# Batch-norm statistics of the first layer: narrow products on TensorE, group statistics over 128 partitions

## The chip, the cores and the metric

One Trainium2 chip, all 8 cores, one launch. The time is the device time in microseconds of the slowest core. A run of the kernel is repeated and the median is given.

## The reference, cut to what matters

The network has four layers over x [32, 192, 64, 64]; each is `x + layer(group_norm(x))`. Only the first layer, a convolution block, is touched here:

```
h = gn(x)                           # 32 groups of 6 channels, each image by itself, eps 1e-5
h = relu(h)
y = conv_general_dilated(h, dw_w, rhs_dilation=(2, 2), padding=((2, 2), (2, 2)), feature_group_count=192)   # 3x3, depthwise
z = einsum('nchw,oc->nohw', y, pw_w)                             # 192 -> 192
zhat = (z - mean(z, axis=(0, 2, 3))) * rsqrt(var(z, axis=(0, 2, 3)) + 1e-5)
x = x + (zhat * gamma + beta)
```

The batch norm needs the mean and the variance of `z` over all 32 images. They follow from the mean of `y` and the products of its channels with each other (the Gram matrix). Every core computes these for the whole batch (there is no communication), and afterwards the output of its own four images.

## The kernel before

`convolution_layer` has a main loop for the statistics and a second part for the core's own images. The batch is taken as 16 pairs of images, and each pair as 16 chunks of 12 channels: 256 steps `s`. For a step the array `patches` [128 partitions, 2 images, 12 channels, 64 columns] is loaded by one DMA of SyncE into one of seven buffers. The 128 partitions hold four members of the dilated image's rows and columns (so that a depthwise 3x3 becomes one product with a 128 x 64 matrix, `toeplitz`), and some values lie twice, or outside with -1e18, so that Relu makes them 0.

What happens to a step:

- VectorE, `see(s)` (L412): bn_stats over partitions 0 to 63, once for each image and group of 6 channels (four a step), and aggregation (L417). It runs four steps ahead.
- GpSimd and TensorE, once for a double `d` of two steps: GpSimd makes squares and sums (L242, L244), TensorE mixes the partitions by one product with `mean_mix` (L332, `mix(d)`), VectorE copies the result out of PSUM (L424, L425, `copy_mixed(d)`), GpSimd makes variance, power -0.5 (L257) and shift (L259), signalled by `scaled`.
- ScalarE (L273): four instructions Relu(scale * x + shift), in place, signalled by `normalised`.
- TensorE, `convolution(s)` (L302): for each channel and image a product of 128 x 64 weights with 64 columns. Image 0 goes to the PSUM partitions 0 to 63, image 1 to 64 to 127. An fp32 product is two passes in the trace, so a step has 48 of them.
- VectorE (L446) and ScalarE (L279) copy half of the result each into `y` [128, 64, 193] (the last column is 1), written with a stride of 193.
- TensorE, `gram(s)` (L319, L323, L324), for the pair of images before: it adds up the products of `y` with itself, four of the 64 positions in each step: first `[a b]` against `[b c 1]`, 128 weights columns and 129 moving ones, then `a` against `a` and `c` against `[c 1]`, of 64 weights columns each. `sum_pair` (L435) adds the bank to SBUF once for each pair of images.

The queues are in the order of the program. TensorE: convolution(s), gram(s), and in odd steps mix((s + 3) / 2). VectorE: in even steps copy_mixed, then see(s + 4), then the copy L446 of step s. ScalarE: Relu of s + 1, then the copy L279 of s. The first 16 steps have no Gram work; behind the last convolution come 16 more Gram steps. SyncE loads step s + 7 when the convolution of s is done.

## Time and profile before

| | |
|---|---|
| time, median of 3 runs | 2764.45 us (2758.4 to 2816.14) |
| the profiled execution | 2759.8 us; its span on the slowest core, 4, is 2758.0 us |
| other cores | 2739.5 to 2756.0 us |
| granted TensorE clock, mean | 0.90 on all cores |
| TensorE busy | 2143.0 us, 78% of the span |
| VectorE busy | 2097.5 us, 76% |
| ScalarE busy | 1627.4 us, 59% |
| GpSimd busy | 399.2 us, 14% |
| DMA | 379.80 MB, 138 GB/s over the span |

These shares are means over four layers with different limits. In the first layer's main loop, about a third of the span, they are far higher, and it has to be read by itself.

### The profile page before, as it was taken

What the parts mean: (1) busy time and instruction counts of PE and PEld (TensorE: products, weight loads), DVE (VectorE), ACT (ScalarE), POOL (GpSimd) and SP (SyncE); (2) the same over time, 40 slices, a digit from 0 to 9 for tenths busy, and PEclk for the clock granted to TensorE, in tenths of its full rate; (3) what the DMA queues carried; (4) which work ended last, traced back from release to release, by engine and by line L of the source; (5) the groups of instructions that cost most, each with busy time, mean ns of one, the idle gap of its engine ahead of it and who ended that gap; (6) DMA issues with size and microseconds to landing.
All of it is one profiled execution on the core that took longest, in us unless ns stands there. A gap on an engine that the chain in (4) does not pass through costs nothing. (4 is left out here: it accounts for less than half of the span.)

```text
span 2758.0 us, 62269 instructions; the slowest of 8 cores (2739.5 to 2758.0 us)
## 1 busy us (share of the span) xinstructions
PE 2143.0 (78%) x25996; PEld 1548.9 (56%) x25996; DVE 2097.5 (76%) x4388; ACT 1627.4 (59%) x2493; POOL 399.2 (14%) x915
## 2 busy tenths in 40 slices
PE   3899999999999997769886553627676637777988
PEld 3799999999999653667664211212211212366766
DVE  5899989999888356544744999998999997554553
ACT  4999999999999121253222656655666664343431
POOL 2444444444443000000000000000000000000000
PEclk9999999999999998889997877868887878898999
DMA  8777777777775432500624000030212126530234
GB/s 276 233 241 237 237 233 241 237 237 238 231 237 174 145 141 83 175 1 12 232 92 148 0 31 34 27 111 16 80 54 76 57 102 201 189 105 1 81 103 160
DMA packets 117160, 379.80 MB, mean 138 GB/s; under 512 B 10256, under 2 KB 23184, under 8 KB 114064
## 3 DMA queue, kind: packets, MB, share of 16 engines
q1 hardware_dynamic: 109968, 363.24, 39.8%
q10 hardware_dynamic: 6912, 12.59, 1.2%
q8 instruction: 205, 3.36, 0.5%
q14 instruction: 75, 0.61, 0.1%
HBM read 312.44 MB, written 63.36 MB: 136 GB/s over the span
## 5 line engine op out<-in xcount | busy, mean ns | idle before, releaser
L273 ACT ACTIVATE stat_patches<-stat_patches,stat_shift,stat_rstd 128x384 f32<-128x384 f32 x1024 | 635.2, 692 | 85.0 <-POOL stat_shift L259 84.6
L412 DVE BATCH_NORM_STATS2 stat_raw<-stat_patches 64x6 f32<-64x384 f32 x1024 | 489.7, 536 | 24.1 <-DMA stat_patches<-patches 24.0
L302 PE MATMUL stat_conv_ps<-stat_patches,held 128*64 128x64 f32 x12288 | 416.0, 225 | 10.4 <-issue 5.6
L302 PEld LDWEIGHTS stat_conv_ps<-stat_patches,held 128*64 128x64 f32 x12288 | 386.2, 139 | 16.0 <-issue 6.7
L319 PE MATMUL stat_gram_ps<-stat_y 128*128 128x129 f32 x2048 | 296.7, 287 | 0.0
L319 PEld LDWEIGHTS stat_gram_ps<-stat_y 128*128 128x128 f32 x2048 | 247.8, 191 | 17.4
L1437 ACT ACTIVATE wkv_own<-wkv_gap,wkv_col 128x512 f32<-128x512 f32 x96 | 69.2, 721 | 264.7 <-DVE wkv_gap L1680 259.3
L279 ACT ACTIVATE stat_y<-stat_conv_ps 128x384 f32<-128x384 f32 x256 | 217.5, 850 | 7.2 <-PE stat_conv_ps L302 6.9
L446 DVE COPY stat_y<-stat_conv_ps 128x384 f32<-128x384 f32 x256 | 210.8, 824 | 7.3 <-PE stat_conv_ps L302 7.3
L1702 DVE TENSOR_TENSOR_SCAN wkv_past<-wkv_own,wkv_past,wkv_gap 128x512 f32<-128x512 f32 x168 | 214.7, 1278 | 0.0
L257 POOL TENSOR_TENSOR stat_rstd<-stat_var,stat_half 128x8 f32<-128x8 f32 x128 | 212.9, 1663 | 10.7
L324 PE MATMUL stat_gram_ps<-stat_y 128*64 128x65 f32 x2048 | 173.9, 228 | 0.0
L323 PE MATMUL stat_gram_ps<-stat_y 128*64 128x64 f32 x2048 | 173.6, 228 | 0.0
L323 PEld LDWEIGHTS stat_gram_ps<-stat_y 128*64 128x64 f32 x2048 | 138.4, 137 | 31.1
L1559 PE MATMUL wkv_job_ps<-held,wkv_wk 128*128 128x512 f32 x96 | 63.9, 753 | 104.2 <-ACT wkv_kvg L1457 47.4
L1559 PE MATMUL wkv_job_ps<-held,wkv_wr 128*128 128x512 f32 x96 | 62.9, 743 | 98.7 <-ACT wkv_kvg L1457 74.9
L324 PEld LDWEIGHTS stat_gram_ps<-stat_y 128*64 128x64 f32 x2048 | 138.4, 137 | 0.0
L1674 DVE TENSOR_TENSOR_SCAN wkv_top<-wkv_col,wkv_top,wkv_kvg 128x512 f32<-128x512 f32 x96 | 123.3, 1285 | 5.4 <-ACT wkv_kvg L1429 5.1
L1708 DVE SCALAR_TENSOR_TENSOR wkv_ratio<-wkv_past,wkv_col,wkv_own 128x1024 f32<-128x1024 f32 x96 | 123.1, 1282 | 1.9
L978 PE MATMUL f_back_vec_ps<-f_planes,f_conv 128*128 128x512 f32 x192 | 104.9, 659 | 24.7 <-DVE f_again L1166 22.3
L1559 PE MATMUL wkv_job_ps<-held,wkv_wv 128*128 128x512 f32 x96 | 66.7, 783 | 69.7 <-ACT wkv_kvg L1429 69.7
L74 POOL TENSOR_TENSOR f_gn_rstd<-f_gn_var,f_gn_half 128x3 f32<-128x3 f32 x4 | 3.4, 848 | 784.2 <-DVE f_gn_sq L87 784.2
(271 smaller groups left out, 4340.7 us busy)
## 6 DMA issues: line engine op xcount, KB each, us to landing
stat_patches<-patches SPq DMA_DIRECT2D x256, 768.0 KB, 4.7
f_again<-after SPq DMA_DIRECT2D x24, 768.0 KB, 5.5
held<-after SPq DMA_DIRECT2D x20, 768.0 KB, 8.9
after<-wkv_h ACTq DMA_DIRECT2D x48, 256.0 KB, 2.0
wkv_h_again<-after SPq DMA_DIRECT2D x16, 768.0 KB, 6.1
after<-f_again SPq DMA_DIRECT2D x12, 768.0 KB, 5.7
out<-f_again SPq DMA_DIRECT2D x12, 768.0 KB, 5.2
held<-L_toeplitz SPq DMA_DIRECT2D x1, 6144.0 KB, 24.4
```

What stands on the lines that cost most here:

```text
L257: pool.tensor_tensor(rstd[:, d % 2, :], var[:, :], half[:, :], ALU.pow).then_inc(scale_steps, 1)
L273: ins = act.activation(at, at, ACT.Relu, bias=shift[:, n // 2 % 2, k:k + 1], scale=rstd[:, n // 2 % 2, k:k + 1])
L279: act.activation(to, of, ACT.Copy).then_inc(read_act, 1)
L302: ins = pe.matmul(conv_ps[64 * image:64 * image + 64, b % BANKS, PATCHES * c:PATCHES * (c + 1)], toeplitz[:, CHUNK * (s % CHUNKS) + GROUP ...
L319: ins = pe.matmul(bank[:, 0:2 * B3 + 1], here[:, n, 0:2 * B3], here[:, n, B3:CH + 1], start=(n == 0), stop=(n == PATCHES - 1), skip_group_ ...
L323: pe.matmul(bank[0:64, CORNER:CORNER + B3], a, a, start=False, stop=(n == PATCHES - 1), skip_group_check=True)
L324: ins = pe.matmul(bank[64:128, CORNER:CORNER + B3 + 1], c, here[:, n, 2 * B3:CH + 1], start=False, stop=(n == PATCHES - 1), skip_group_che ...
L412: ins = dve.bn_stats(raw[:, s % 2, image * JOBS + g, :], patches[0:64, s % BUFFERS, image, GROUP * g:GROUP * (g + 1), :].rearrange("p c n ...
L446: dve.tensor_copy(to, of).then_inc(read_dve, 1)
L1559: pe.matmul(bank, w[:, BLOCK[t, t], :], of(t), start=True, stop=False)
L1674: dve.tensor_tensor_scan(flip(d, top[:, d, BODY[d]]), col[:, MINUS_DECAY, t:t + 1].to_broadcast([P, T]), flip(d, k[:, c * T:(c + 1) * T]), ...
L1702: dve.tensor_tensor_scan(flip(d, past[:, d, which, :]), flip(d, own[:, u % 3, which, SHIFTED[d]]), flip(d, gap[:, u % 2, :]), past[:, d, w ...
```

## The change

The main loop of the first layer is rearranged.

- TensorE has products of 64 weights columns only. Each `[a b]` product becomes one for `a` and one for `b`, with the same 129 moving columns, to the lower and upper half of the bank's partitions. The mix product becomes twelve (four for the means, eight for the moments), each to one half of the partitions, with 8 or 4 moving columns.
- The statistics are taken over all 128 partitions, each with half of the elements: `patches` has 17 instead of 16 columns for each of its four parities (816 instead of 768 KB a step), and bn_stats reads every second one from the third on, 192 elements instead of 384. Its raw output (mean and sum of squares of even and odd elements) goes to the mix directly; VectorE has no aggregation, GpSimd only squares the means.
- Relu(x - mean) takes the place of Relu(rstd * x + shift), and rstd is applied where the convolution's result is copied out of PSUM. Three of the four Relu of a step stay with ScalarE; the fourth goes to VectorE, with a semaphore of its own (`last_normalised`) which only the second half of a convolution waits for.
- ScalarE's Relu waits for the mean (`copied`); the copies out of PSUM wait for `scaled`. rstd and the negated mean have three buffers.
- VectorE's order: see(s + 4), then copy_mixed in even steps, then the centring of s + 1, then the copy of s.

```diff
+        patches = sb("patches", [P, BUFFERS, IMAGES, CHUNK, PARITIES * COLUMN])      # 4 * 17
+        def job(s, image, g):
+            return patches[:, s % BUFFERS, image, GROUP * g:GROUP * (g + 1), :].rearrange("p c (a n) -> p (c a) n", n=COLUMN)
+        def centring(s, image, g):
+            k = (s % 2 * IMAGES + image) * JOBS + g
+            return job(s, image, g)[:, :, 0:COLUMN - 1], minus_mean[:, s // 2 % SCALES, k:k + 1]
...
# GpSimd
-                pool.wait_ge(aggregated, 2 * d + 2)
-                pool.wait_ge(mixed, d)
-                pool.tensor_tensor(sq[0:64, :], mv[0:64, d % 2, :, 0], mv[0:64, d % 2, :, 0], ALU.mult).then_inc(scale_steps, 1)
-                pool.tensor_tensor(mv[0:64, d % 2, :, 1], mv[0:64, d % 2, :, 1], sq[0:64, :], ALU.add).then_inc(squared, 1)
+                pool.wait_ge(seen, 2 * d + 2)
+                means = raw[:, d % 2, :, 1::3]
+                pool.tensor_tensor(squares[:, d % 2, :, :], means, means, ALU.mult).then_inc(squared, 1)
...
-                pool.tensor_tensor(rstd[:, d % 2, :], var[:, :], half[:, :], ALU.pow).then_inc(scale_steps, 1)
-                pool.tensor_tensor(shift[:, d % 2, :], minus_mean[:, :], rstd[:, d % 2, :], ALU.mult).then_inc(scaled, 1)
+                pool.tensor_tensor(rstd[:, d % SCALES, :], var[:, :], half[:, 0:2 * JOBS], ALU.pow).then_inc(scaled, 1)
...
# ScalarE
-                    act.wait_ge(scaled, n // 2 + 1)
-                            ins = act.activation(at, at, ACT.Relu, bias=shift[...], scale=rstd[...])
+                    act.wait_ge(copied, n // 2 + 1)
+                    for image, g in ACT_CENTRES:                                      # (0, 0), (1, 0), (0, 1)
+                        at, offset = centring(n, image, g)
+                        ins = act.activation(at, at, ACT.Relu, bias=offset)
-                    act.activation(to, of, ACT.Copy).then_inc(read_act, 1)
+                    act.wait_ge(scaled, s // 2 + 1)
+                    act.activation(to, of, ACT.Copy, scale=by).then_inc(read_act, 1)
...
# TensorE
+                    if j == 1:
+                        pe.wait_ge(last_normalised, s + 1)
...
-                    ins = pe.matmul(bank[:, 0:2 * B3 + 1], here[:, n, 0:2 * B3], here[:, n, B3:CH + 1], ...)
+                    for part in (slice(0, B3), slice(B3, 2 * B3)):
+                        pe.matmul(bank[part, 0:2 * B3 + 1], here[:, n, part], here[:, n, B3:CH + 1], ...)
...
-                pe.matmul(mix_ps[:, 0:4 * SETS], mean_mix[:, :], mv[:, d % 2, :, :], start=True, stop=True).then_inc(mixed, 1)
+                for half_of in range(2):
+                    for part in (slice(0, 64), slice(64, 128)):
+                        pe.matmul(mix_ps[part, MEANS], mean_mix[:, 0, part], sums[:, :, 1 + 3 * half_of], ...)
+                terms = [(0, squared_means[:, :, 0]), (0, squared_means[:, :, 1]), (1, sums[:, :, 2]), (1, sums[:, :, 5])]
+                for n, (w, term) in enumerate(terms):
+                    for image, part in enumerate((slice(0, 64), slice(64, 128))):
+                        ins = pe.matmul(mix_ps[part, MOMENTS], mean_mix[:, w, part], term..., ...)
...
# VectorE
-                        ins = dve.bn_stats(raw[:, s % 2, ...], patches[0:64, s % BUFFERS, image, ...])
+                        ins = dve.bn_stats(raw[:, s // 2 % 2, ...], job(s, image, g)[:, :, 2::2])
-                for k in range(SETS):
-                    ins = dve.bn_aggr(mv[0:64, s // 2 % 2, s % 2 * SETS + k, :], raw[:, s % 2, k, :])
...
             for s in range(-LEAD, STEPS):
+                if s + LEAD < STEPS:
+                    see(s + LEAD)
                 if s % 2 == 0 and 0 <= s + 2 < STEPS:
                     copy_mixed((s + 2) // 2)
-                if s + LEAD < STEPS:
-                    see(s + LEAD)
+                if 0 <= s + 1 < STEPS:
+                    at, offset = centring(s + 1, *DVE_CENTRE)                         # (1, 1)
+                    dve.wait_ge(copied, (s + 1) // 2 + 1)
+                    dve.tensor_scalar(at, at, offset, 0.0, ALU.add, ALU.max).then_inc(last_normalised, 1)
                 if s >= 0:
                     dve.wait_ge(conv_made, JOBS * s + 1)
                     y_free(dve, s)
+                    dve.wait_ge(scaled, s // 2 + 1)
-                    dve.tensor_copy(to, of).then_inc(read_dve, 1)
+                    dve.tensor_scalar(to, of, by, None, ALU.mult).then_inc(read_dve, 1)
```

## Rows read from the trace of the kernel before

**Rows 1.** Window 332 to 532 us: length, busy us (PE, PEld, DVE, ACT, POOL), PEclk, DMA share, GB/s.

```profile
332.00:532.00 200.00, 199.21 (x4355) 185.04 (x4354) 181.15 (x602) 186.52 (x298) 86.91 (x208) 1.00 0.71 238
```

**Rows 2.** Groups by line, 60 to 860 us: busy us, mean ns, idle before.

```profile
L273 ACT ACTIVATE stat_patches<-stat_patches,stat_shift,stat_rstd 128x384 f32<-128x384 f32 x951 | 590.1, 692 | 50.0 <-POOL stat_shift L259 49.6
L412 DVE BATCH_NORM_STATS2 stat_raw<-stat_patches 64x6 f32<-64x384 f32 x950 | 454.3, 536 | 0.2 <-issue 0.2
L302 PE MATMUL stat_conv_ps<-stat_patches,held 128*64 128x64 f32 x11404 | 383.2, 224 | 8.6 <-issue 5.6 <-ACT stat_patches L273 3.0
...
L279 ACT ACTIVATE stat_y<-stat_conv_ps 128x384 f32<-128x384 f32 x238 | 202.2, 850 | 5.1 <-PE stat_conv_ps L302 4.9
...
L446 DVE COPY stat_y<-stat_conv_ps 128x384 f32<-128x384 f32 x237 | 195.1, 823 | 0.0
```

**Rows 3.** TensorE, time line: first Gram step, last convolution, first steps without convolution.

```profile
88.74 1.62 PE L302 MATMUL stat_conv_ps<-stat_patches,held 128*64 128x64 f32 x48
...
894.98 1.57 PE L302 MATMUL stat_conv_ps<-stat_patches,held 128*64 128x64 f32 x48
896.48 1.16 PE L319 MATMUL stat_gram_ps<-stat_y 128*128 128x129 f32 x8
...
898.18 1.16 PE L319 MATMUL stat_gram_ps<-stat_y 128*128 128x129 f32 x8
```

**Rows 4.** Time line of a double step: start us, length, engine, what.

```profile
403.18 1.57 PE L302 MATMUL stat_conv_ps<-stat_patches,held 128*64 128x64 f32 x48
...
404.68 1.16 PE L319 MATMUL stat_gram_ps<-stat_y 128*128 128x129 f32 x8
...
405.76 0.13 PEld L323 LDWEIGHTS stat_gram_ps<-stat_y 128*64 128x64 f32 x1
...
405.82 0.14 PEld L323 LDWEIGHTS stat_gram_ps<-stat_y 128*64 128x64 f32 x1
...
405.87 0.22 PE L323 MATMUL stat_gram_ps<-stat_y 128*64 128x64 f32 x1
...
406.22 0.22 PE L323 MATMUL stat_gram_ps<-stat_y 128*64 128x64 f32 x1
...
406.38 0.40 PE L332 MATMUL stat_mix_ps<-stat_mv,stat_mean_mix 128*128 128x16 f32 x2
...
406.70 1.27 PE L302 MATMUL stat_conv_ps<-stat_patches,held 128*64 128x64 f32 x36
```

**Rows 5.** TensorE time line elsewhere: 128-column runs, narrow 512-column passes.

```profile
1218.10 4.07 PE L923 MATMUL f_back_vec_ps<-f_spatial,f_spatial_in 128*128 128x128 f32 x35
...
1700.42 1.08 PE L1563 MATMUL wkv_job_ps<-held,wkv_wr 128*64 128x512 f32 x4
```

**Rows 6.** Single lines of VectorE and ScalarE: min/median/max ns, first to last start.

```profile
L488 DVE BATCH_NORM_STATS2 stat_raw_x<-stat_y x16: 677/682/683, 1087.9 to 1100.9; 128x6 f32<-128x512 f32 x16
...
L1760 DVE TENSOR_SCALAR wkv_spread<-wkv_spread x16: 426/427/429, 1911.9 to 2378.1; 128x512 f32<-128x512 f32 x16
...
L1437 ACT ACTIVATE wkv_own<-wkv_gap,wkv_col x96: 707/722/726, 1509.3 to 2282.3; 128x512 f32<-128x512 f32 x96
...
L1440 ACT ACTIVATE wkv_own<-wkv_own x96: 612/614/620, 1510.5 to 2283.5; 128x512 f32<-128x512 f32 x96
```

**Rows 7.** Two windows with heavy transfers; DMA issue of the patches (us to landing).

```profile
0.00:60.00 60.00, 17.34 (x362) 16.40 (x364) 31.26 (x113) 25.33 (x40) 14.75 (x39) 0.97 0.86 277
...
892.00:925.00 33.00, 33.00 (x518) 29.58 (x516) 2.14 (x4) 4.09 (x7) 0.00 (x0) 1.00 0.82 269
...
stat_patches<-patches SPq DMA_DIRECT2D x256, 768.0 KB, 4.7
```

**Rows 8.** Time line of the start.

```profile
30.88 0.58 PE L332 MATMUL stat_mix_ps<-stat_mv,stat_mean_mix 128*128 128x16 f32 x2 [30.88 <-POOL stat_mv L244]
...
34.71 4.90 ACT L273 ACTIVATE stat_patches<-stat_patches,stat_shift,stat_rstd 128x384 f32<-128x384 f32 x8 [32.70 <-POOL stat_shift L259]
...
37.37 5.39 PE L302 MATMUL stat_conv_ps<-stat_patches,held 128*64 128x64 f32 x96
```

More of the change, by code:

```diff
@@ new lines, in _ @@
+                pool.tensor_tensor(squares[:, d % 2, :, :], means, means, ALU.mult).then_inc(squared, 1)
+                pool.wait_ge(copied, d + 1)
+                for image, part in enumerate((slice(0, 64), slice(64, 128))):
+                    mean = minus_mean[part, d % SCALES, :].rearrange("p (s i g) -> p i s g", i=IMAGES, g=JOBS)[:, image]
+                    ins = pool.tensor_tensor(sq[part, :].rearrange("p (s g) -> p s g", g=JOBS), mean, mean, ALU.mult)
+                ins.then_inc(scale_steps, 1)
@@ L267, in _ @@
                     n = s + 1
-                    act.wait_ge(scaled, n // 2 + 1)
-                    for image in range(IMAGES):
-                        for g in range(JOBS):
-                            at = patches[:, n % BUFFERS, image, GROUP * g:GROUP * (g + 1), :].rearrange("p c n -> p (c n)")
-                            k = n % 2 * SETS + image * JOBS + g
-                            ins = act.activation(at, at, ACT.Relu, bias=shift[:, n // 2 % 2, k:k + 1], scale=rstd[:, n // 2 % 2, k:k + 1])
+                    act.wait_ge(copied, n // 2 + 1)
+                    for image, g in ACT_CENTRES:
+                        at, offset = centring(n, image, g)
+                        ins = act.activation(at, at, ACT.Relu, bias=offset)
                     ins.then_inc(normalised, 1)
@@ L318, in gram @@
                 for n in slots:
-                    ins = pe.matmul(bank[:, 0:2 * B3 + 1], here[:, n, 0:2 * B3], here[:, n, B3:CH + 1],
-                                    start=(n == 0), stop=(n == PATCHES - 1), skip_group_check=True)
+                    for part in (slice(0, B3), slice(B3, 2 * B3)):
+                        pe.matmul(bank[part, 0:2 * B3 + 1], here[:, n, part], here[:, n, B3:CH + 1],
+                                  start=(n == 0), stop=(n == PATCHES - 1), skip_group_check=True)
                 for n in slots:
@@ L396, in _ @@
         def _(dve):
-            dve.memset(half[:, :], -0.5)
+            dve.memset(half[:, :], -0.5).then_inc(prepared, 1)
             dve.memset(ones[:, :], 1.0)
@@ L1994, in patches_of @@
     v = np.pad(v, [(0, 0)] * 6 + [(1, 1), (0, 0)], constant_values=OUTSIDE)
-    v = np.stack([v[:, :, :, :, :, :, m:m + half:2] for m in MEMBERS])
+    ends = v[:, :, :, :, :, :, [1, 2, 3, half]]
+    v = np.stack([np.concatenate([v[:, :, :, :, :, :, m:m + half:2], ends[:, :, :, :, :, :, n:n + 1]], axis=6) for n, m in enumerate(MEMBERS)])
     v = v.transpose(1, 3, 0, 5, 2, 4, 6, 8, 7)
-    return np.ascontiguousarray(v).reshape(BATCH // 2, CH // chunk, P, 2, chunk, 64)
+    return np.ascontiguousarray(v).reshape(BATCH // 2, CH // chunk, P, 2, chunk, 68)
 def build(nc, x, patches, out, par):
```

86 lines of the change are left out of this document (47 added, 39 removed).

## The prediction

> **What bounds the kernel now.** I read in this order: the table by stage, the groups of instructions, one double step on the time line, the waits that these show, and last the transfers. The change touches the first layer only; it ends near 1100 us [rows 6], and its main loop (256 steps, the convolution and the Gram sums) runs from 37.4 to about 925 us [rows 3, 8]. In that loop TensorE is busy in 199.2 of 200 us, VectorE in 181, ScalarE in 186.5, and the 16 DMA engines 0.71 of the time at 238 GB/s, all at the granted clock 1.00, the 2.4 GHz level [rows 1]. TensorE is then the bound, but ScalarE is only 7% behind it, so a gain in TensorE is worth its size only if ScalarE gets shorter as well. The waits agree: TensorE's products waited 8.6 us in 800 us, while ScalarE lost 50 us to GpSimd's shift [rows 2].
>
> From the first step with Gram work (88.74 us) to the last convolution (894.98) there are 239 steps in 806.2 us, 3.373 us each [rows 3]. The time line of a double step shows what TensorE does in it [rows 4]; what matters is the distance from start to start, since the ends are modelled. 64-column products come in pairs on the two halves of the array, and a pair (one of two passes of each product) takes 0.0585 us (L323 from 405.87 to 406.22, six pairs). So the convolution's 24 pairs are 1.404 us; from 403.18 to 404.68 it is 1.50, thus 0.096 go into the turn to 128 columns. The eight wide passes L319 take 1.08 us. In a long run a wide pass of 128 columns takes 0.112 (35 in 4.07 us, the last one's 0.275 off [rows 5]), so eight are 0.896 and 0.19 is lost at the turn in and out. The first 64-column pair behind them takes 0.11 instead of 0.0585: 0.05 more. One step: 1.404 + 0.096 + 0.896 + 0.19 + 0.05 + 0.468 (eight pairs L323/L324) = 3.10 us. Every second step ends with the mix product L332: from the last L323 (406.22) to the convolution (406.70) 0.48 instead of 0.06, so 3.10 + 0.42 = 3.52, as measured (403.18 to 406.70), and the next step's first pair loses 0.05 again. A double is 2 x 3.10 + 0.47 = 6.67 against 6.75 on average; the missing 0.08 are scattered stalls, which I leave as they are.
>
> **The change part by part.**
> *Gram products.* Each 128 x 129 product becomes two of 64 x 129, side by side. The turns go: 0.096 + 0.19 + 0.05 = 0.336 us a step. The eight passes become eight pairs with 129 moving columns. A pass takes 0.112 for 128 columns in the wide form [rows 5] and 0.0585 for 64 in the narrow form [rows 4], the same 0.84 ns a column and a few ns; so a narrow pair with 129 columns is 0.1125, eight are 0.90, as before. That two narrow products with long moving operands do run together shows in L1563: four passes of 512 columns in 1.08 us, where one behind the other would need three times 0.43 and the last one's length [rows 5]. Net: 0.33 us a step off TensorE.
> *Mix products.* One product (two passes) becomes twelve of 64 columns (24 passes, 12 pairs) with 4 or 8 moving columns. With so few columns the weight load rules: a 64-column load takes 0.054 (L323's loads at 405.76 and 405.82, the second pass at 405.87 [rows 4]), the same as a pair. I take 12 x 0.0585 = 0.70. Lower bound 12 x 0.054 = 0.65; upper bound the second pass of L332, 0.14 behind the first [rows 4], for every pair: 1.7. So a double pays 0.70 for 0.47: +0.23 (from +0.18 to +1.2). I lean to the lower end, since loads of 64 columns are seen to run under the products in every pair. There is no turn around it any more.
> Double: -0.66 + 0.23 = -0.43; over 239 steps: 119.5 x 0.43 = 51 us. The last 16 Gram steps have neither convolution nor mix and take 1.70 us each (896.48 to 898.18 [rows 3]); they lose 0.33 each: 5 us.
> *ScalarE.* Four Relu of a step (2.47 us for four, 0.69 each) become three without a scale operand: 1.85 us. An operand costs about 0.1: L1437 has one and takes 0.721, L1440 none and 0.614 [rows 6]. Its copy L279 gets one: 0.85 to 0.95. Sum 2.6 to 2.8 us a step, against 3.3 now. Its waits on the shift go: it now waits for the negated mean only, so `pow` leaves its path and lies beside the convolution. The copy L279 waits for `rstd` of a chain that began a whole double earlier.
> *VectorE.* bn_stats of 64 x 384 at 1.92 us for four becomes 128 x 192. Per element: 0.683 for 512 and 0.536 for 384 give 1.15 ns [rows 6]; 192 fewer take 0.2 off each, so 1.1 us for four. The lower bound is that; the upper bound is 1.92, if reading every second element costs what writing with a stride costs in L446 (0.824 for 384, against 0.427 for 512 contiguous in L1760 [rows 2, 6]). Aggregation goes. Added: one centring of 128 x 384: 0.36 by L1760, 0.82 by L446. I take 1.1 and 0.4, as the runs read are 16 contiguous elements and the stride is two only. The copy from PSUM gets an operand, 0.82 to 0.9; the two small copies are 0.25 a double. Sum 1.1 + 0.4 + 0.85 + 0.13 = 2.5 us a step (now 0.906 of 3.373, 3.06; 3.75 at all upper ends).
> *Order and waits.* VectorE now looks at new patches before the mixed copy. The copy waits for mix (end of TensorE's odd step), and behind it are queued the centring of step s+1 and the copy of s. From the end of mix: copies 0.25, centring to 0.8; the convolution half that needs it starts 2.77 + 0.7 later. The statistics that mix needs are seen at the start of VectorE's odd step, and not near its end behind copies, so they are ready some 2 us before mix is due (1.37 of Gram work and half a convolution lie between). GpSimd has fewer and smaller operations. None of this reaches TensorE. The semaphore waits added (rstd's and minus_mean's three buffers) look back two doubles and cost nothing.
> *Transfers.* 768 KB become 816 KB (0.836 MB). At 3.16 us a step that is 265 GB/s, against 238 now. The first 60 us moved 277 GB/s at share 0.86, and the 33 us behind the last convolution 269 at 0.82, the other cores being at the same place [rows 7]. At full share that would be 322 to 328, an estimate from these two. So it fits, with little to spare. Landing after issue takes 4.7 us [rows 7]; the transfer is issued when a buffer is left, seven steps ahead, and is first read four steps ahead: some 8 us.
> *Start.* The first convolution stands at 37.37 behind: mix 30.88, then the copies, GpSimd's chain with `pow` until 34.71, and the first four Relu [rows 8]. Without `pow` and shift, with three Relu and larger loads: mix at 31.3, 0.95 for it and the latencies, copies 0.3, three Relu 1.85, 0.4 for waits: near 34.8, so 2.5 us earlier. Sixteen steps without Gram work take 51.4 us now (37.37 to 88.74), 3.2 each, bound by ScalarE and its chain. After: ScalarE 2.7, transfers 0.836 MB at 277 to 322 GB/s 3.0 to 2.6: 43 to 48 us. Together 5 to 11 us less; I take 8.
> *Sum.* 51 + 5 + 8 = 64. The profiled execution took 2759.8 us (its span 2758.0), 0.2% under the median 2764.45. 2759.8 - 64 = 2696 us, 2.5% under the median. A measurement of this kernel can tell about 2% from no change, here 2709 us and below.
>
> **The rivals.**
> 1. *Transfers become the bound.* If 8 cores together get no more than 250 GB/s each, a step takes 0.836/250 = 3.34 us and nearly all of the 51 us is lost: 2759.8 - 7 - 13 = 2740. For it: share 0.82 at 269 GB/s, and median landings of 4.7 us for what the engines could move in 2.5. Against: 277 GB/s over the first 60 us, and 322 by its share [rows 7].
> 2. *The mix is dear.* Twelve pairs of 0.14, 1.7 us: +1.0 a double over my value, 119.5 x 1.0 = 120: 2815; half of it: 2755. For it: each small product has its own weights, and L332 has 0.14 between its passes. Against: that one is 128 wide, and twice 0.054 of load is most of its 0.14.
> 3. *The other side: weights that aren't hidden.* With 129 columns, each narrow pass would wait for its own load of 0.054: 8 x 0.054 = 0.43 a step, 256 x 0.43 = 110: 2806, slower by 1.5%. It decides as soon as more than 0.25 us of load a step lie open (64/256). Against it: a pair of 64 columns takes 0.0585 while its load takes 0.054, and L1563's 512 columns in two pairs and 1.08 us show that narrow passes stream no faster per column than wide ones; load and stream in turn would be 0.11 a pair [rows 4, 5].
> The Trainium skill, TensorE: Matmul & The Clock Gate, section Part 3 (The mechanism), says that a weight load overlaps running products only where the row groups differ; both halves here use all 128 rows, so by it this rival would hold. The rows of this case speak against that (0.0585 a pair, where it would give 0.11).
> 4. *VectorE becomes the bound.* With the upper ends (1.92 + 0.82 + 0.9 + 0.13 = 3.75 us a step): 0.38 x 239 = 90 more than before, less 13: 2837. It needs both strided costs at once.
>
> **How the numbers follow.** Forecast 0.62 (2680 to 2712 us: ramp 5 to 10, mix +0.18 to +0.4). Rival 1: 0.14. Rival 2, mostly its half: 0.12. Rival 3: 0.06. Rival 4: 0.06. Predicted: 2696. The range 2676 to 2745 holds the forecast, rival 1 and a part of rival 2. Faster by over 2%: 0.60, the forecast but for its top; within 2% (2709 to 2820): 0.33, rivals 1, 2 and 3 with that top; slower: 0.07.
>
> **What would show it.** Right: steps between convolution starts of 2.8 and 3.5 us in place of 3.15 and 3.53; no L319 step above 0.92 us; twelve mix pairs within 0.75 us; TensorE above 99% busy, VectorE near 80%, ScalarE near 85%; DMA share 0.8 at 265 GB/s; first convolution near 35 us. Wrong: ends of idle time on VectorE that name patches (rival 1), 1.5 us of mix (2), 0.17 us between 129-column pairs (3), bn_stats above 0.45 us (4).

## The result

The changed kernel takes 2821.91 us (median of four runs, 2819.87 the fastest). Its ratio to the kernel before is 1.0214, with a 95% interval from 1.0191 to 1.0237: 2.1% slower (slower beyond doubt; whether by over 2%, the interval leaves open), where 2696 us, 2.5% faster, were forecast. The range of 2676 to 2745 us does not hold it, and none of the four rivals is what happened. The profiled execution has a span of 2821.0 us on its slowest core. (Some executions of any kernel on the eight cores are some per cent longer; the ratios leave them out, so a ratio can lie below that of two medians.)

Where the time went is read off the time line first. The first convolution starts at 38.43 us (37.37 before), the first Gram step at 84.70 (88.74), the last convolution at 964.17 (894.98) [rows 3, 8]. So 239 steps took 879.5 us, 3.680 each, where they took 3.373. Behind the last convolution the kernel needs 1856.8 us, before 1863.0. All of the loss, and more, lies in the loop.

The windows of the changed kernel, columns as in [rows 1]: length, busy time of PE, PEld, DVE, ACT and POOL, granted clock, DMA share, GB/s.

```profile
332.00:532.00 200.00, 177.33 (x4934) 174.79 (x4933) 126.67 (x381) 125.27 (x215) 59.96 (x157) 0.97 0.68 224
100.00:860.00 760.00, 669.71 (x18827) 659.49 (x18827) 480.18 (x1457) 478.08 (x818) 236.04 (x617) 0.98 0.70 229
```

In the window of [rows 1] TensorE stands still for 23 of 200 us (0.8 before), VectorE and ScalarE have fallen to 63% each, and the transfers move less than before, 224 GB/s. No engine and no queue is full. Such a picture speaks against a new bound; TensorE waits for something that is neither. The groups, 60 to 860 us, answer to [rows 2]:

```profile
L319 PE MATMUL stat_conv_ps<-stat_patches,held 128*64 128x64 f32 x10457 | 378.8, 227 | 77.6 <-issue 75.2 <-ACT stat_patches L287 2.4
...
L287 ACT ACTIVATE stat_patches<-stat_patches,stat_minus_mean 128x384 f32<-128x384 f32 x654 | 345.8, 596 | 0.0
L439 DVE BATCH_NORM_STATS2 stat_raw<-stat_patches 128x6 f32<-128x192 f32 x870 | 245.3, 345 | 7.4 <-DMA stat_patches<-patches 7.2
...
L294 ACT ACTIVATE stat_y<-stat_conv_ps,stat_rstd 128x384 f32<-128x384 f32 x219 | 212.4, 970 | 294.5 <-PE stat_conv_ps L319 294.3
L475 DVE TENSOR_SCALAR stat_y<-stat_conv_ps,stat_rstd 128x384 f32<-128x384 f32 x218 | 200.6, 920 | 164.4 <-PE stat_conv_ps L319 164.4
...
L469 DVE TENSOR_SCALAR stat_patches<-stat_patches,stat_minus_mean 128x384 f32<-128x384 f32 x218 | 88.9, 408 | 0.0
```

VectorE and ScalarE now wait for the convolution (164 and 295 us), and the convolution waits for `issue`, which means that the profile shows no semaphore and no engine that held it. The chain of waits splits TensorE's, 100 to 860 us (in total, times, longest). Before, then after:

```profile
PE stat_conv_ps L302 <- issue: 5.6, 9, 1.9
```

```profile
PE stat_conv_ps L319 <- issue: 71.4, 55, 2.9
PE stat_mix_ps L358 <- issue: 6.4, 5, 1.8
PE stat_gram_ps L337 <- issue: 5.1, 6, 1.9
PE stat_gram_ps L342 <- issue: 3.1, 4, 1.9
PE stat_gram_ps L341 <- issue: 2.2, 3, 1.4
```

They fall on whatever TensorE is doing, in the middle of groups of products that depend on nothing new. The time line of a double step (start us, length, idle time before in brackets) answers to [rows 4]:

```profile
402.89 0.70 PE L319 MATMUL stat_conv_ps<-stat_patches,held 128*64 128x64 f32 x18
403.41 0.28 PE L337 MATMUL stat_gram_ps<-stat_y 128*64 128x129 f32 x1
405.56 0.99 PE L337 MATMUL stat_gram_ps<-stat_y 128*64 128x129 f32 x14 [1.87 <-issue]
...
406.85 0.23 PE L353 MATMUL stat_mix_ps<-stat_raw,stat_mean_mix 128*64 128x8 f32 x2
...
407.52 0.25 PE L319 MATMUL stat_conv_ps<-stat_patches,held 128*64 128x64 f32 x1
```

At 403.41 the first Gram pass has begun; the next starts 2.15 us later, although it reads the same tile. What runs is as quick as forecast: the twelve mix products take 0.67 us (406.85 to 407.52).

**What the gaps have in common.** The page lists the DMA queues (packets, MB, share of 16 engines). The kernel before, then the one after:

```profile
q8 instruction: 205, 3.36, 0.5%
```

```profile
q8 instruction: 244, 4.00, 0.6%
```

A packet of this queue is 16 KB. TensorE runs 52,632 instructions before and 62,614 after (every product is two passes, each with a load); divided by the packets they give 256.7 and 256.6: one packet brings 256 TensorE instructions. I then numbered TensorE's instructions in the trace and noted where in the number modulo 256 the gaps of over 0.35 us, from the start of one to the start of the next, stand. From 85 to 880 us of the changed kernel all 80 stand at the same place of 256; before, 9 of 10. That is the end of a block of instructions. Around the gap above: the last block boundary is passed at 399.28, the fetch of the following block starts only at 403.39, takes 0.95 us, and TensorE goes on at 405.56, 1.2 us behind its end. A fetch takes 0.96 us and about 1.4 go by until the block is used, so it must start within some 2 us of the boundary, as a block lasts 4.2 us in this kernel when nothing holds it. It starts 2.1 us behind (median; 0.8 to 4.1 hold nine in ten).

The Trainium skill, Runtime: NRT & Kernel Launch, section Instruction fetch mechanics, says that each engine's code is refilled in blocks of 16 KiB, which are 256 instructions, over a DMA queue of the sequencer, and calls the cost "mostly hidden". The trace agrees on the block; here the cost is not hidden (100.9 us in 760, the mean of 8 cores).

The clock adds to it. Neighbouring stretches of the changed kernel:

```profile
328.00:331.40 3.40, 1.76 (x59) 1.68 (x56) 0.97 (x5) 1.58 (x4) 1.54 (x5) 1.00 0.85 245
331.40:334.80 3.40, 2.68 (x42) 2.68 (x43) 1.95 (x6) 0.67 (x1) 0.44 (x2) 0.50 0.05 18
334.80:338.20 3.40, 3.40 (x99) 3.40 (x97) 1.84 (x6) 2.56 (x6) 0.31 (x1) 1.00 0.75 230
```

In the first, TensorE is stopped for half of the time; then the granted clock stands at 0.50, the 1.2 GHz level, and is back at 1.00 in the third. From the first Gram step to the end of the loop this core has eleven such stretches, 41 us in all, and none in the kernel before; half of the 41, about 20 us, is an estimate of what they cost, and an upper one, as TensorE also stands still in them.

### The profile page after: what moved, and what is told of

Its sections match the earlier page's. It is cut to its first block and busy times, and to the rows that moved or that the text cites. A ratio compares the mean times of both kernels' runs of the same rounds, so it can differ in the third digit from the quotient of the medians.

```text
span 2821.0 us, 71452 instructions; the slowest of 8 cores (2799.6 to 2821.0 us)
## 1 busy us (share of the span) xinstructions
PE 2127.1 (75%) x30860; PEld 1580.3 (56%) x30860; DVE 1919.2 (68%) x3619; ACT 1423.3 (50%) x2237; POOL 320.1 (11%) x787
## 5 line engine op out<-in xcount | busy, mean ns | idle before, releaser
L319 PE MATMUL stat_conv_ps<-stat_patches,held 128*64 128x64 f32 x12288 | 444.8, 227 | 85.3 <-issue 81.5
L319 PEld LDWEIGHTS stat_conv_ps<-stat_patches,held 128*64 128x64 f32 x12288 | 411.1, 142 | 94.4 <-issue 89.6
L287 ACT ACTIVATE stat_patches<-stat_patches,stat_minus_mean 128x384 f32<-128x384 f32 x768 | 406.0, 596 | 32.7 <-DVE stat_minus_mean L450 32.7
L294 ACT ACTIVATE stat_y<-stat_conv_ps,stat_rstd 128x384 f32<-128x384 f32 x256 | 248.2, 969 | 333.3 <-PE stat_conv_ps L319 333.1
L475 DVE TENSOR_SCALAR stat_y<-stat_conv_ps,stat_rstd 128x384 f32<-128x384 f32 x256 | 235.5, 920 | 186.6 <-PE stat_conv_ps L319 186.5
L439 DVE BATCH_NORM_STATS2 stat_raw<-stat_patches 128x6 f32<-128x192 f32 x1024 | 288.7, 345 | 39.8 <-DMA stat_patches<-patches 39.6
L337 PE MATMUL stat_gram_ps<-stat_y 128*64 128x129 f32 x4096 | 293.5, 280 | 5.4 <-issue 5.3
L337 PEld LDWEIGHTS stat_gram_ps<-stat_y 128*64 128x64 f32 x4096 | 242.4, 141 | 7.2 <-issue 7.0
L342 PEld LDWEIGHTS stat_gram_ps<-stat_y 128*64 128x64 f32 x2048 | 156.6, 140 | 5.0 <-issue 4.9
L341 PEld LDWEIGHTS stat_gram_ps<-stat_y 128*64 128x64 f32 x2048 | 156.5, 140 | 4.1 <-issue 4.1
L275 POOL TENSOR_TENSOR stat_rstd<-stat_var,stat_half 128x4 f32<-128x4 f32 x128 | 133.2, 1041 | 10.7
L264 POOL TENSOR_TENSOR stat_sq<-stat_minus_mean 64x4 f32<-64x4 f32 x256 | 63.7, 249 | 551.0 <-DVE stat_minus_mean L450 543.5
```

What stands on the lines that cost most here:

```text
L275: pool.tensor_tensor(rstd[:, d % SCALES, :], var[:, :], half[:, 0:2 * JOBS], ALU.pow).then_inc(scaled, 1)
L287: ins = act.activation(at, at, ACT.Relu, bias=offset)
L294: act.activation(to, of, ACT.Copy, scale=by).then_inc(read_act, 1)
L319: ins = pe.matmul(conv_ps[64 * image:64 * image + 64, b % BANKS, PATCHES * c:PATCHES * (c + 1)], toeplitz[:, CHUNK * (s % CHUNKS) + GROUP ...
L337: pe.matmul(bank[part, 0:2 * B3 + 1], here[:, n, part], here[:, n, B3:CH + 1], start=(n == 0), stop=(n == PATCHES - 1), skip_group_check=True)
L341: pe.matmul(bank[0:64, CORNER:CORNER + B3], a, a, start=False, stop=(n == PATCHES - 1), skip_group_check=True)
```

## The experiments

**The theories.** A: TensorE is stopped at the end of a block of 256 instructions, because the fetch of the next one comes late while patches are being transferred; the change has put 368 instructions into a double step instead of 292 (192 of the convolution, 128 in place of 96 of Gram, 48 in place of 4 of mix) into less time of its own, so a block lasts shorter than a fetch may take. B: the gaps belong to TensorE's narrow products or to the change's other parts, whatever the DMA engines do. A1 and A2 are two forms of A: that the way in which the patches are handed over rules the delay, or that the DMA engines' load alone does. The table sums up all runs but the last, late_mix; names with "paced" have the transfer in halves by channel, except turnless_paced and those ending in "image", which have it by image. "Instr." is TensorE's instructions in a double step; "block" the median time of 256 of them without the gap at its end; "late" the median from a boundary to the start of the next fetch; "gaps" the time lost at block ends from 100 to 860 us; all of these, and the step, are means or medians over 8 cores (paced: gaps of cores 4 to 7). "Share" is that of the DMA engines from 100 to 860 us on the slowest core.

```
                  instr.  block us  late us  gaps us  step us  share  ratio to before [95%]
before             292     6.1       1.8       4.9     3.37     0.71
after              368     4.2       2.1     100.9     3.66     0.70   1.0214 [1.0191, 1.0237]
light              368     4.2       1.5      48.4     3.32     0.45   0.9905 [0.9881, 0.9929]
none               368     4.2       0.5       3.2     3.09     0.16   0.9690 [0.9661, 0.9719]
wide_gram          336     5.2       2.1      29.1     3.62     0.72   1.0187 [1.0162, 1.0211]
narrow_only        324     5.0       2.1      47.7     3.34     0.74   0.9963 [0.9951, 0.9975]
turnless           292     5.5       2.1      25.7     3.28     0.74   0.9900 [0.9875, 0.9925]
lean_gram          336     4.7       2.6      83.2     3.51     0.73   1.0119 [1.0018, 1.0219]
lean               312     4.8       2.9      98.1     3.37     0.77   0.9974 [0.9959, 0.9988]
split2             368     4.2       2.1      96.2     3.61     0.75   1.0190 [1.0172, 1.0208]
split4             368     4.2       2.3     102.2     3.62     0.84   1.0234 [1.0181, 1.0288]
paced              368     4.3       2.3     103.0     3.65     0.78   1.0250 [1.0214, 1.0286]
paced_image        368     4.2       2.1      81.1     3.50     0.76   1.0114 [1.0068, 1.0160]
narrow_paced       324     5.0       2.4      47.1     3.33     0.82   0.9957 [0.9910, 1.0005]
lean_paced         312                                                 0.9989 [0.9950, 1.0029]
turnless_paced     292     5.6       1.8      11.4     3.25     0.83   0.9901 [0.9868, 0.9933]
lean_paced_image   312     4.8       2.6      72.6     3.24     0.85   0.9892 [0.9872, 0.9912]
```

(The expectations below count 290 and 322 where the table has 292 and 324.)

### Fewer bytes, the same instructions: light and none

light, the changed kernel with every other step's transfer cut to one of 12 channels, and none, with every step's:

```
-  sp.dma_start(patches[:, s % BUFFERS], chunks[...])
+  part = slice(0, 1 if s % 2 else CHUNK)        # light; none: slice(0, 1)
+  sp.dma_start(patches[:, s % BUFFERS, :, part], chunks[...][:, :, part])
```

> The changed kernel, but from step 7 on the transfers of odd steps carry only 1 of the 12 channels (the other 11 keep what the buffer held), so a double moves 54% of the bytes; nothing else is changed. Theory A (TensorE waits for its own instructions, whose 16 KB blocks come by DMA and stand behind the patches' transfers): the gaps of over 0.35 us between TensorE instructions inside the main loop fall from 113 us in 800 us to under 25, the steps come to 2.78 and 3.42 us nearly everywhere, and the time is 2680 to 2715 us. Rival B (the fetch of instructions is too slow by itself at this rate of consumption, one block in 4.65 us, whatever else moves): gaps and time stay as in the changed kernel, 2810 to 2830.

> From its eighth step on every step brings in only one of its 12 channels, so that most of the convolution works on old data; instructions, queues and waits stay. Theory A (a block of 256 TensorE instructions comes late because its transfer shares the DMA engines with the patches): as good as no gap over 350 ns is left (under 10 in the loop, from 85), the step falls to TensorE's own 3.08 to 3.15 us and the time to 2675 to 2695 us. Theory B (the gaps are in TensorE's program, whatever the DMA engines do): 80 or more gaps, 2800 to 2825 us. If about half the gaps stay, as with every other step's transfer thinned, something beside the transfers delays the blocks: 2725 to 2745 us.

light takes 2736 us (0.9905) and keeps half of the gaps: less gain than A asked for, far from B. none takes 2677.85 us (0.969), inside what A gave. From 100 to 800 us TensorE has no idle time at all; the window is that of the slowest core:

```profile
100.00:800.00 700.00, 700.00 (x20796) 700.00 (x20794) 527.70 (x1610) 528.64 (x905) 258.21 (x678) 1.00 0.13 27
```

The boundary at 403.92 of core 4 is followed by a fetch at 404.00, and the one at 408.27 is passed without a pause. Its time line also shows the change's own work undisturbed (core 4):

```profile
402.15 1.60 PE L320 MATMUL stat_conv_ps<-stat_patches,held 128*64 128x64 f32 x48
403.58 1.05 PE L338 MATMUL stat_gram_ps<-stat_y 128*64 128x129 f32 x16
404.93 1.57 PE L320 MATMUL stat_conv_ps<-stat_patches,held 128*64 128x64 f32 x48
406.33 1.05 PE L338 MATMUL stat_gram_ps<-stat_y 128*64 128x129 f32 x16
...
408.35 0.43 PE L320 MATMUL stat_conv_ps<-stat_patches,held 128*64 128x64 f32 x8
```

From start to start the convolution takes 1.40 to 1.43, Gram 1.35, the mix 3.42 - 1.40 - 1.35 = 0.67: 2.78 + 3.42 a double. From the first Gram step to the last convolution it is 3.093 us a step on each of the eight cores; the forecast without its stalls was 3.12 (2.77 and 3.47). With the same 368 instructions and none of the gaps, B falls. What the measured step of 3.68 (core 4) is made of can be estimated: 3.09 of own work, 0.49 of gaps at block ends (100.9 us, the mean of 8 cores, in 206.5 steps), at most 0.09 of low clock (half of 41 us in 239 steps); together 3.67.

### Fewer instructions, the same bytes

wide_gram, the changed kernel with its first two Gram products as one of 128 columns again:

```
-  for part in (slice(0, B3), slice(B3, 2 * B3)):
-      pe.matmul(bank[part, 0:2 * B3 + 1], here[:, n, part], ...)
+  pe.matmul(bank[:, 0:2 * B3 + 1], here[:, n, 0:2 * B3], ...)
```

> The changed kernel with the one 128-column Gram product of before in place of the two of 64 columns: eight products a double fewer (32 TensorE instructions), and the turns of the array are back. Theory A: TensorE's own work is 2 x (2.78 + 0.33) + 0.70 = 6.9 us a double for 336 instructions, 49 a us in place of 55, so fewer gaps: 20 to 60 us in 800; time 2770 to 2800, little above the kernel before. If the gaps had to do with narrow products with 129 columns: no gaps at all, 2765.

It took 2814.53 us, outside what I expected; the step is 3.62. But its gaps fell to 29.1 us, as A says. What the turns and the mix are worth stands on its time line (core 4):

```profile
403.27 1.57 PE L319 MATMUL stat_conv_ps<-stat_patches,held 128*64 128x64 f32 x48
404.77 1.16 PE L336 MATMUL stat_gram_ps<-stat_y 128*128 128x129 f32 x8
...
406.37 0.36 PE L352 MATMUL stat_mix_ps<-stat_raw,stat_mean_mix 128*64 128x8 f32 x8
...
407.04 1.60 PE L319 MATMUL stat_conv_ps<-stat_patches,held 128*64 128x64 f32 x48
```

From start to start the convolution takes 1.50 and Gram 1.60, where none has 1.40 and 1.35: the turns between 128 and 64 columns are worth 0.35 us a step. The mix takes 0.67, against 0.42 of the kernel before (from 3.10 to 3.52 in the prediction's reading): 0.25 more a double step, where 0.23 was forecast. So the saving is there, and the gaps take it away. (These add up to 3.44 a step; 3.62 less the gaps, 0.14, leaves 3.48. The 0.04 between them I have not traced.)

narrow_only, the kernel before with its 128-column Gram product alone cut in two (the same edit the other way round):

> The kernel before, with its 128-column Gram product alone cut in two of 64 columns: 322 TensorE instructions a double step in place of 290, the same columns in all, no turn between products of 64 and of 128 columns. Theory A (blocks of instructions): the step's own work falls to ScalarE's 3.33 us at the most, but the blocks last only 5.3 us, so 20 to 40 gaps appear where there were 9: step 3.38 to 3.48 us, 2765 to 2790 us. Theory B (the number of instructions is no matter, the aggregates and the new mix are what costs): the gain of the turns is left whole, step 3.30 to 3.33 us, 2748 to 2756 us.

2754.67 us: by its time this is what B gave (2748 to 2756), and not what A gave (2765 to 2790); the step, 3.34, lies between the two. The gaps at block ends decide for A all the same: they rose from 4.9 to 47.7 us, and core 4 has 50 of them where it had 9 before; A asked for 20 to 40, and under B nothing would have raised them. What A had too high was the step's own time. TensorE's waits, 100 to 860 us:

```profile
PE stat_conv_ps L302 <- issue: 30.6, 37, 1.9
PE stat_mix_ps L333 <- POOL stat_mv L244: 22.0, 61, 0.4
PE stat_gram_ps L320 <- issue: 6.1, 8, 1.6
```

TensorE, now faster, waits for GpSimd's statistics, which it did not before.

turnless, the kernel before with three Gram products a slot, all of 64 columns; it streams the same columns in each half of the array as narrow_only, with 292 instructions in place of 324:

```
   for n in slots:
       for part in (slice(0, B3), slice(B3, 2 * B3)):
-          pe.matmul(bank[part, 0:2 * B3 + 1], here[:, n, part], here[:, n, B3:CH + 1], ...)
+          pe.matmul(bank[part, part.start:CH + 1], here[:, n, part], here[:, n, part.start:CH + 1], ...)
-  for n in slots:
-      pe.matmul(bank[0:64, CORNER:CORNER + B3], a, a, ...)
       pe.matmul(bank[64:128, CORNER:CORNER + B3 + 1], c, ...)
```

> The kernel before with three 64-column Gram products a slot: no turn, and 290 TensorE instructions a double step as it had before, where cutting its wide product in two gave 322. Theory A (a block of 256 instructions lasts as long as its instructions): with the same own work as the cut in two, the gaps at block ends fall from 50 of 45 us to at most 25 of 20 us, step 3.24 to 3.31 us, 2728 to 2748 us. Theory B (it is the dense stream of narrow products, not its number of instructions): 40 to 60 such gaps, 2748 to 2757 us.

2741.89 us (0.990), as A gave; the gaps at block ends are 25.7 us, a little over its 20 and about half of the 47.7 (33 of them on core 4, where A gave at most 25 and B 40 to 60). TensorE's waits, 100 to 860 us:

```profile
PE stat_mix_ps L330 <- POOL stat_mv L244: 34.6, 81, 0.8
PE stat_conv_ps L302 <- issue: 15.4, 22, 1.6
```

The columns are the same and TensorE's own time nearly so (a Gram step takes 1.32 in place of 1.35 us from start to start), with one tenth fewer instructions and half of the lost time, which points to the number of instructions. The order within a slot does change, TensorE waits for GpSimd 35 in place of 22 us, and VectorE adds up three pieces in place of two; no run takes these apart.

lean_gram, the changed kernel with the same three products, and lean, which also lets GpSimd add the two halves of each bn_stats result so that the mix needs 6 products:

```
-  pool.tensor_tensor(squares[:, d % 2, :, :], means, means, ALU.mult)
+  pool.tensor_tensor(raw[:, d % 2, :, 0::3], means, means, ALU.mult)
+  pool.tensor_tensor(both[:, d % 2], raw[:, d % 2, :, 0:3], raw[:, d % 2, :, 3:6], ALU.add)
...
-  terms = [(0, squares even), (0, squares odd), (1, sums even), (1, sums odd)]
+  terms = [(0, both[:, d % 2, :, 0]), (1, both[:, d % 2, :, 2])]
```

> The changed kernel with three Gram products a slot in place of four (the first 64 channels against all 193 columns in one product), the same columns streamed in each half of the array: 336 TensorE instructions a double step in place of 368. Theory A (blocks of instructions): 8% more time a block, 35 to 60 gaps in place of 85, step 3.35 to 3.50 us, 2740 to 2780 us. Theory B (the number of instructions is no matter): 2815 to 2825 us.

> The same three Gram products a slot, and GpSimd adds the two halves of each bn_stats result, so that the mix needs 6 products in place of 12: 312 TensorE instructions a double step in place of 368. Theory A (blocks of instructions): TensorE's own work falls to about 2.95 us a step, the transfers' 3.16 us at 265 GB/s and then the remaining gaps set it: 10 to 35 gaps, step 3.20 to 3.35 us, 2700 to 2745 us, faster than both kernels. Theory B: the gaps stay as many (80 or more), only the mix's 0.3 us a double step is won: 2780 to 2800 us.

Both came out between what A and B gave, lean_gram at 2801.44 (fastest 2785.89), lean at 2757.42 us. The steps fell to 3.51 and 3.37, but the gaps stayed (83 and 98 us, where I expected half and a third): the transfers came closer together (share 0.77 at 250 GB/s in lean), and the fetch started later, 2.6 and 2.9 us behind the boundary. I read this as a feedback that I had left out of the expectation: what TensorE wins makes the DMA engines busier, and they give a part of it back as late blocks. It is argued from these two runs and not shown by itself. And it is how long a block lasts that counts, not the number of instructions alone: wide_gram and lean_gram have 336 each, and lose 29 us at 5.2 us a block and 83 us at 4.7.

### How the transfer is handed over

split2 and split4: each step's transfer as two (by image) or four pieces, issued together. paced: two halves by channel, the first issued half a step earlier. paced_image: two halves by image, the first issued when the whole was, the second half a step later:

```
+  for j in range(JOBS):
+      sp.wait_ge(conv_made, JOBS * (s - BUFFERS + 1) + j)
+      sp.dma_start(patches[:, s % BUFFERS, j], chunks[...][:, j])
```

> The changed kernel with each step's patches loaded by two DMAs, one for each image, in place of one; the same bytes. Theory A1 (a block of instructions waits for the piece of a transfer that a DMA engine is working on, so smaller pieces make it come sooner): gaps fall by a half or more, 2740 to 2780 us. Theory A2 (it waits for everything that is queued before it, or for the memory's bandwidth): no difference, 2810 to 2830. If issuing twice costs SyncE and the transfers something, up to 2850.

> As split2, with four DMAs a step (image by half of the channels). A1: the gaps shrink further, 2700 to 2750 us, unless the smaller pieces of 1.6 KB make the transfers themselves slower. A2: 2810 to 2830 or slower.

> The changed kernel with each step's transfer in two halves of six channels, the first half issued half a step earlier than before, when the first job of the convolution has read its channels, the second when the second has. Bytes and instructions of TensorE stay. Theory A1 (a block's transfer waits behind the patches already handed to the DMA engines, so it is the size of each handover that counts): the wait from one block to the start of the next one's transfer falls from 2.2 us (median) to 1.3 to 1.7, gaps from 85 to 30 to 55, step 3.35 to 3.50 us, 2745 to 2780 us. Theory A2 (the engines' load alone counts): gaps stay at 80 to 95, as with two transfers issued together, 2810 to 2825 us.

> The same with the halves by image (pieces of 3264 bytes a partition in place of two of 1632): the first half issued where the whole transfer was, the second half a step later. Theory A1: as with the halves by channel, 2745 to 2780 us, if the half that comes later is still in time for bn_stats; if it is not, VectorE shows waits on a DMA and the time is 2790 or more. Theory A2: 2810 to 2825 us.

split2 (2814.81), split4 (2832.54) and paced (2834.68 us) leave the gaps as they are, and none is told from the changed kernel: neither smaller pieces nor an earlier first half shorten the delay. paced_image is better (2793.66 us, 1.0114, gaps 81). This is the branch that its expectation gave for halves that come too late (2790 or more): from 84 to 880 us of core 4 VectorE waits 58.3 us for patches, where paced waits 0.8. Why halves by image help and halves by channel do not stays open; the first are pieces of 3264 bytes a partition and the second one is issued later, the others are two of 1632 and the first is issued earlier.

The moment of handing over matters in another way, which the trace of the changed kernel shows (8 cores, boundaries from 100 to 860 us). Of 1204 boundaries 505 are passed within 2 us of the issue of a step's patches: there the next block's fetch starts 3.3 us behind the boundary (median), and 85% of them end in a gap. For the 452 passed 3 us or more after the latest issue it starts 1.4 us behind, and 13% end in a gap. The first group holds 84% of the time lost, the second 6%. So a block is late when its boundary falls just behind a handover, and the load of the DMA engines alone, as A2 has it, is not the whole of it.

> The kernel with three Gram products a slot and six mix products (312 TensorE instructions a double step, step 3.37 us with 85 gaps) with its transfers in halves by channel, issued as each half is read. Theory A1: 15 to 45 gaps, step 3.20 to 3.28 us (the transfers' 3.16 us is next), 2705 to 2725 us: faster than both kernels. Theory A2: 2750 to 2762 us, as without.

> The kernel before with its 128-column Gram product in two of 64 columns (step 3.33 us, 45 us of gaps at block ends, 24 us of waits for the group statistics) and the same halves. Theory A1: the gaps at block ends fall to under 20 us, the step to 3.24 to 3.30 us, where ScalarE is next: 2730 to 2745 us. Theory A2: 2748 to 2757 us, as without.

lean_paced: 0.9989 [0.995, 1.0029], no change against the kernel before and no gain over lean. narrow_paced: 0.9957 [0.991, 1.0005], as narrow_only. Halves by channel gained nothing in any of the three.

> The same with each step's transfer in halves by image, the second issued half a step after the first, as in the run where that took 1% off the changed kernel. If spreading the load shortens the longest delays of a block: gaps at block ends under 10 us, 2720 to 2740 us; if late halves make VectorE wait for a DMA, 2745 to 2760 us.

> The kernel with three Gram products a slot and six mix products, with halves by image, the second half a step later. The same theory: 1% less than without (2757), 2722 to 2740 us; if VectorE's waits on the late halves cost what they win, 2750 to 2765 us.

turnless_paced: 2733.28 us, 0.9901, within its forecast; block gaps 11.4 in place of 25.7 us (under 10 were expected), but the ratio is that of turnless, as TensorE then waits longer for GpSimd's statistics (46.7 us in place of 33.4, core 4, 84 to 880 us). lean_paced_image: 2731.73 us, 0.9892 [0.9872, 0.9912], the lowest time that does the whole work, though turnless and turnless_paced are not told from it; 1.1% under the kernel before and 3.2% under the changed one. Its window, 100 to 860 us:

```profile
100.00:860.00 760.00, 692.57 (x17921) 681.10 (x17922) 558.82 (x1649) 536.82 (x919) 286.72 (x802) 1.00 0.85 256
```

The DMA engines are 0.85 busy at 256 GB/s, and it still loses 72.6 us at block ends.

### The start: late_mix

The changed kernel with mix(1) issued behind convolution(0) instead of ahead of it:

```
+  if s == 0:
+      mix(1)
-  if s % 2 and s + 3 < STEPS:
+  if s % 2 and s != -1 and s + 3 < STEPS:
       mix((s + 3) // 2)
```

> The changed kernel with the mix of the second double step issued behind the first convolution instead of ahead of it; all else stays. If that mix, which waits for bn_stats of a step that VectorE sees last, is what held the first convolution at 38.4 us: it starts at 35.5 to 36.8 us, with the whole 2 us shorter (2817 to 2821). If it was the Relu work alone: 38.2 to 38.6 us, no change.

The time line of the changed kernel's start, then that of late_mix (core 4 in both):

```profile
32.90 0.60 PE L353 MATMUL stat_mix_ps<-stat_raw,stat_mean_mix 128*64 128x8 f32 x8 [32.90 <-DMA stat_affine<-L_affine]
...
34.66 3.14 ACT L287 ACTIVATE stat_patches<-stat_patches,stat_minus_mean 128x384 f32<-128x384 f32 x6 [32.65 <-DVE stat_minus_mean L450]
...
34.83 1.14 DVE L439 BATCH_NORM_STATS2 stat_raw<-stat_patches 128x6 f32<-128x192 f32 x4 [0.20 <-DMA stat_patches<-patches]
...
35.84 1.04 POOL L275 TENSOR_TENSOR stat_rstd<-stat_var,stat_half 128x4 f32<-128x4 f32 x1
...
36.85 0.22 POOL L259 TENSOR_TENSOR stat_squares<-stat_raw 128x16 f32<-128x16 f32 x1
37.13 0.60 PE L353 MATMUL stat_mix_ps<-stat_raw,stat_mean_mix 128*64 128x8 f32 x8 [2.78 <-POOL stat_squares L259]
...
38.43 1.85 PE L319 MATMUL stat_conv_ps<-stat_patches,held 128*64 128x64 f32 x30
```

```profile
32.19 0.60 PE L353 MATMUL stat_mix_ps<-stat_raw,stat_mean_mix 128*64 128x8 f32 x8 [32.19 <-DMA stat_affine<-L_affine]
...
35.63 2.92 PE L319 MATMUL stat_conv_ps<-stat_patches,held 128*64 128x64 f32 x48 [1.99 <-ACT stat_patches L287]
```

The convolution starts 2.8 us earlier, 0.7 of it because the first mix of this run stands at 32.19 in place of 32.90: the mix of the second double, queued ahead of the convolution, was what held it. That mix waited for its squares. VectorE had the statistics at 35.97, but GpSimd begins to square them only at 36.85, as it runs `pow` (L275) for the first double until then. The first mix also stands 2.0 us later than before (32.90 for 30.88), since it waits for the third of the small loads; that this load comes later because the patches ahead of it are larger now is likely, and no run shows it. The whole did not get shorter (2826.45 us the fastest of three, 1.028 [1.0195, 1.0365]): its steps and gaps are those of the changed kernel (3.66 us, 101 us), and so few runs can't show 3 us.

## Why the prediction was wrong

One step turns the sign, and it is the second of this list; the start was off too, by little. In the order of the prediction:

- *TensorE's own work:* right. The turns were to give 0.336 us a step, the mix to cost 0.23 a double. none shows steps of 2.78 and 3.42 where 2.77 and 3.47 were worked out, wide_gram a mix of +0.25 and turns of 0.35. A Gram step alone takes 1.35 (966.92 to 968.27 us) where 1.37 follows from the forecast.
- *"The missing 0.08 are scattered stalls, which I leave as they are"*: this is the step that failed. I saw them, 5.6 us of `issue` in [rows 2], and took them for a constant without a reason. They were the first sign of a limit that lies a little beyond the kernel before: its block of 256 instructions lasts 6.1 us, the changed one 4.2, against the 4.2 to 5.3 us that a late fetch needs (1.8 to 2.9 to its start, 0.96 for it, 1.4 to its use; the slowest starts, at 4.1, make it 6.5). The sum counted TensorE's time and nowhere its instructions, though their number was in the change: 368 in place of 292. I had left 0.04 us a step for stalls (0.08 a double); gaps and clock came to 0.58: 0.54 x 239 = 129 us, against the 126 by which time and forecast differ.
- *ScalarE and VectorE:* within 14% of the forecast. bn_stats took 0.345 (four in 1.14 us, 1.1 forecast), the centring 0.408 (0.4), the Relu 0.596 (three in 1.6, 1.85 forecast), the copies 0.970 and 0.920 (0.95 and 0.9 were the upper ends). The busy shares of 80% and 85% were not seen, because all waited for TensorE; 0.75 each in none.
- *Order and waits:* right; from 84 to 880 us of core 4 TensorE waited once for another engine, 1.7 us for a Relu.
- *Transfers:* that they fit was never put to the test at 265 GB/s, as the step stayed long. 256 GB/s at share 0.85 in lean_paced_image is the nearest. The estimate of 322 to 328 at full share is 2% low: 972 to 980 us of the changed kernel, behind the last convolution, have a share of 1.00 at 334 GB/s.

```profile
972.00:980.00 8.00, 8.00 (x168) 7.96 (x164) 0.00 (x0) 0.00 (x0) 0.00 (x0) 0.83 1.00 334
```

That they could hold up TensorE without being full themselves was not among the rivals: rival 1 let them fill up first.
- *Start and ramp:* 8 us forecast, 4.0 measured (88.74 to 84.70). The ramp is inside what I gave (46.3 us, 43 to 48); the first convolution is not (38.43 for 34.8), as I followed mix(0) and not mix(1), which is queued behind it, ahead of the convolution.
- *Rival 3, weights that aren't hidden,* is refuted. 16 passes of 129 columns take 0.11 us a pair (Gram step 1.35 us in none, of it 0.47 for the eight short pairs), where load and stream in turn would be 0.17. The Trainium skill, TensorE: Matmul & The Clock Gate, section Part 3 (The mechanism), says that a weight load overlaps running products only when the row groups differ; by that sentence these loads would have been exposed. The trace does not agree: both halves use all 128 rows, and the pair takes 0.11.

## What to carry to other kernels

Count the instructions of the busiest engine beside its time, and ask how long 256 of them last. In these runs, with the DMA engines 0.70 to 0.77 busy, blocks of 6.1 us lost 5 us in 760, blocks of 5.5 us 26, and blocks of 4.2 us 101: cutting products smaller gave the time that it saved back as `issue` stalls, and the same columns in fewer instructions (turnless; lean_gram by its step) was what helped. And an `issue` entry in the kernel before, however small, can be the first sign of a limit just beyond the present pace: ask what it is before leaving it as a constant.

## What the runs showed of the hardware

- The fetch of a block of TensorE's instructions starts 0.5 us behind the boundary at 37 GB/s of transfers (none), 1.5 at 138 (light), and 1.8 to 2.9 at 229 to 256 (all others), and takes 0.94 to 1.02 us throughout. It is the start that is late, not the transfer. Among the busy runs the share does not order it: 1.8 at 0.83 (turnless_paced), 2.9 at 0.77 (lean). What does is the latest issue of patches: 3.3 us when the boundary comes within 2 us of it, 1.4 when it comes 3 us or more after (the changed kernel). Which part of the chip holds it back was not shown: smaller pieces (split4) and an earlier first half (paced) did not shorten it.
- The clock fell within the loop in the changed kernel (41 us at the 1.2 GHz level on core 4 from 85 to 880 us; the stretch shown begins within a standstill of TensorE of 2.4 us) and not in none up to 800 us. The length of the gaps in all does not settle it: lean has as much of them, and 0 to 14 us at that level on its cores.
- Products of 64 columns on the two halves of the array hide one another's weight loads as long as they alternate: 1.40 us for 24 pairs of the convolution, 0.67 for the mix's twelve, which makes 0.056 a pair with 4 or 8 columns.
